# Two query tiles of each attention head take their maximum by pairs of keys

### What does this kernel compute?

```python
def _L0_attn_ref(x, w_qkv, w_proj, b_proj):          # x: 4 x 1024 x 128, 16 heads of 8
    qkv = (x @ w_qkv).reshape(B, L, 3, H, Dh)
    ...
    attn = jnp.einsum('bhid,bhjd->bhij', q, k) * scale
    attn = attn + phi_bias(L)[None, None]
    attn = jax.nn.softmax(attn, axis=-1)
    out = jnp.einsum('bhij,bhjd->bhid', attn, v)
    ...
x = x + 0.5 * _L0_ffn_ref(_layernorm(x), router_w, router_b, w1, b1, w2, b2)
x = x + _L0_attn_ref(_layernorm(x), w_qkv, w_proj, b_proj)
x = x + 0.5 * _L0_ffn_ref(_layernorm(x), router_w, router_b, w1, b1, w2, b2)
```

### Which lines change?

In tiles 1 and 5 of the order of work the second matmul of `score` runs over 64 rows instead of 32, and the queries of its second 32 rows have had their sign turned by GpSimd (`turn_round`). It so makes the difference of the scores of key j and key j+512 with the sign turned: first half less second half. ScalarE writes the relu of minus that, and VectorE takes the maximum over 512 sums, score plus relu, in one `tensor_tensor_reduce`. The other six tiles are reduced as before, but without `negate`; the constant rows of `kbias` take the minus instead.

```diff
--- before.py
+++ after.py
@@ -799,8 +799,9 @@
         maxop, s_mop = g.maxop, g.s_mop
         prob = [g.big[:, s * KT * PBLK:(s + 1) * KT * PBLK] for s in range(2)]
         vst = [m.sb(f"vst{s}", [P, KT, VW]) for s in range(2)]
-        nmax = [m.sb(f"nmax{s}", [P, KT]) for s in range(2)]
+        qmax = [m.sb(f"qmax{s}", [P, KT]) for s in range(2)]
         none = m.sb("none", [P, KT])
+        more, junk = m.sb("more", [P, HALF]), m.sb("junk", [P, HALF])
         mpart = [m.sb(f"mpart{s}", [P, 4, KT], BF16) for s in range(2)]
         mrow = [m.sb(f"mrow{s}", [P, 4 * KT], BF16) for s in range(2)]
         osum = [m.sb(f"osum{s}", [P, HALF]) for s in range(2)]
@@ -811,6 +812,7 @@
         s_one = m.sem("s_one")
         s_s, s_max = m.sem("s_s"), m.sem("s_max")
         s_mp, s_mt = m.sem("s_mp"), m.sem("s_mt")
+        s_less, s_more, s_go = m.sem("s_less"), m.sem("s_more"), m.sem("s_go")
         s_t, s_exp = m.sem("s_t"), m.sem("s_exp")
         s_diag, s_vst = m.sem("s_diag"), m.sem("s_vst")
         s_pv, s_ev = m.sem("s_pv"), m.sem("s_ev")
@@ -845,6 +847,7 @@
 
 
         ORDER = [0, 4, 1, 5, 2, 6, 3, 7]
+        PAIRED = [1, 5]
         TURN = 16 * NBUF
         BANK = [n % 3 for n in range(TURN - 1)] + [1]
         BANK_AGE = [min(a for a in range(1, TURN) if BANK[n - a] == BANK[n]) for n in range(TURN)]
@@ -971,14 +974,16 @@
 
                     b, qt, u = (r + 2) % NBUF, ORDER[n], 2 * (n % 2)
                     if n == 0:
-                        pe.wait_ge(s_mop[b], 64 * filled(q, r, 2))
+                        pe.wait_ge(s_less, i + 3)
                     if later(at, 2, 1) or n >= 2:
                         pe.wait_ge(s_max, 8 * (i + 2) + n - 1)
                     for half in range(2):
-                        lo = 32 * (u + half)
+
+                        both = half == 1 and n in PAIRED
+                        lo, hi = 32 * (u + half - both), 32 * (u + half) + SROWS
                         last = nc.tensor.matmul(psS[n % 2][:, half, :],
-                                                maxop[b][lo:lo + SROWS, 0, qt % 4 * P:(qt % 4 + 1) * P],
-                                                maxop[b][lo:lo + SROWS, 1, :], start=True, stop=True)
+                                                maxop[b][lo:hi, 0, qt % 4 * P:(qt % 4 + 1) * P],
+                                                maxop[b][lo:hi, 1, :], start=True, stop=True)
                     last.then_inc(s_s, 1)
 
                 def gather(p):
@@ -1123,8 +1128,17 @@
                         dve.wait_ge(s_s, 8 * (i + 2) + n + 1)
                         if n == 0 and later(at, 2, 2):
                             dve.wait_ge(s_mp, i + 1)
-                        nc.vector.tensor_reduce(nmax[r % 2][:, qt:qt + 1], psS[n % 2][:], AX.XY, ALU.max,
-                                                negate=True).then_inc(s_max, 1)
+                        if n in PAIRED:
+
+                            dve.wait_ge(s_more, len(PAIRED) * (i + 2) + PAIRED.index(n) + 1)
+                            dve.sem_inc(s_go, 1)
+                            nc.vector.tensor_tensor_reduce(
+                                out=junk[:], in0=psS[n % 2][:, 0, :], in1=more[:], scale=1.0,
+                                scalar=-3.0e38, op0=ALU.add, op1=ALU.max,
+                                accum_out=qmax[r % 2][:, qt:qt + 1]).then_inc(s_max, 1)
+                        else:
+                            nc.vector.tensor_reduce(qmax[r % 2][:, qt:qt + 1], psS[n % 2][:], AX.XY, ALU.max)\
+                                .then_inc(s_max, 1)
             def reciprocals(b):
                 dve.wait_ge(g.s_den_in[b], 16)
                 if b >= 2:
@@ -1260,6 +1274,16 @@
         def _(act):
             def step(i, r, at, q):
                 for n in range(16):
+                    if live(at, 2) and n % 4 == 2 and n // 2 in PAIRED:
+
+                        k = PAIRED.index(n // 2)
+                        act.wait_ge(s_s, 8 * (i + 2) + n // 2 + 1)
+                        if k == 0 and later(at, 2, 1):
+                            act.wait_ge(s_max, 8 * (i + 1) + PAIRED[-1] + 1)
+                        if k > 0:
+                            act.wait_ge(s_max, 8 * (i + 2) + PAIRED[k - 1] + 1)
+                        nc.scalar.activation(more[:], psS[n // 2 % 2][:, 1, :], ACT.Relu, scale=-1.0)\
+                            .then_inc(s_more, 1)
                     if live(at, 0):
                         act.wait_ge(s_t, 16 * i + n + 1)
                         if n == 0 and later(at, 0, 2):
@@ -1301,7 +1325,7 @@
                                                 bias=less[:, s, j:j + 1], scale=rstd[:, s, j:j + 1])
                 last.then_inc(s_xn, 1)
 
-            steps(act, step, -1, 66)
+            steps(act, step, -2, 66)
             for n in range(LEAD, groups):
                 act.wait_ge(s_var, n + 1)
                 nc.scalar.activation(std[:, n % 2, :], var[:, n % 2, :], ACT.Sqrt).then_inc(s_std, 1)
@@ -1313,14 +1337,32 @@
             pool.wait_ge(s_one, 5)
             nc.gpsimd.memset(none[:], 0.0)
 
+            def turn_round(b, age):
+
+
+                pool.drain()
+                pool.wait_ge(s_mop[b], 64 * age)
+                for n in PAIRED:
+                    lo, c = 32 * (2 * (n % 2) + 1), ORDER[n] % 4 * P
+                    tile = maxop[b][lo:lo + SROWS, 0, c:c + P]
+                    nc.gpsimd.tensor_tensor(tile, none[lo:lo + SROWS, 0:1].to_broadcast([SROWS, P]), tile,
+                                            ALU.subtract)
+                    pool.drain()
+                pool.sem_inc(s_less, 1)
+
+            pool.drain()
+            for b in range(2):
+                turn_round(b, 1)
             x = g.xt
             nc.gpsimd.tensor_tensor(x, x, g.bproj[:].unsqueeze(1).to_broadcast([P, NT, D]), ALU.add)
             pool.drain()
             diag = g.const[:, C_DIAG:C_DIAG + KT * P].rearrange("p (k q) -> p k q", q=P)
 
             def step(i, r, at, q):
+                if at == -1:
+                    turn_round(2, 1)
                 if live(at, 1):
-                    mp, nm = mpart[(r + 1) % 2], nmax[(r + 1) % 2]
+                    mp, nm = mpart[(r + 1) % 2], qmax[(r + 1) % 2]
                     pool.wait_ge(s_max, 8 * (i + 2))
                     if later(at, 1, 2):
                         pool.wait_ge(s_mt, i)
@@ -1336,6 +1378,8 @@
                         vst[r % 2][:, :, 0:DH].unsqueeze(1),
                         g.v[:, bass.ds(i, 1), :, :]).then_inc(s_vst, 1)
                     for h in range(2):
+                        if h == 1 and live(at, 3):
+                            turn_round((r + 3) % NBUF, filled(q, r, 3))
                         pool.wait_ge(s_exp, 16 * i + 8 * (h + 1))
                         dst = diag_blocks(prob[r % 2], h)
                         nc.gpsimd.tensor_tensor(dst, dst, diag[:, 4 * h:4 * h + 4, :],
@@ -1460,7 +1504,7 @@
             qbias[3 + a, t] = (-sign).astype(bf16)
             kbias[a * KT + t] = (tile == t).astype(bf16)
             kbias[(3 + a) * KT + t] = np.where(tile == t, part.astype(np.float32), np.float32(0)).astype(bf16)
-    kbias[6 * KT:] = np.ones((2, L), bf16)
+    kbias[6 * KT:] = -np.ones((2, L), bf16)
 
     const = np.zeros((P, C_END), np.float32)
     const[:, C_ID:C_ID + P] = np.eye(P)
```

### What does the profiler show before the change?

One profiled execution on the slowest core, in us unless ns is written; L12 is line 12 of the kernel. 1 busy time (PEld: TensorE's weight loads), 2 busy tenths in 40 slices (PEclk: granted clock), 3 DMA queues, 4 the chain that ended last, 5 costly groups with the idle time before them and its releaser, 6 DMA issues. The chain is left out here.

```text
span 1118.8 us, 36169 instructions
## 1 busy us (share of the span) xinstructions
PE 978.7 (87%) x11663; PEld 547.5 (49%) x11667; DVE 912.5 (82%) x1801; ACT 726.8 (65%) x1573; POOL 358.1 (32%) x468
## 2 busy tenths in 40 slices
PE   5529998584999999999999999999999998639996
PEld 4429998340333333333333333333333346639996
DVE  6448886547999999999999999999999976548885
ACT  1014443461888888888888888888888884224443
POOL 1623444003232322323232323232332323524333
PEclk9999999795999999999999999999999997569998
DMA  9622221685222222222222222222222444622220
GB/s 291 249 67 68 67 66 35 183 278 159 56 70 69 71 73 60 74 69 65 73 60 74 72 61 71 68 70 71 61 75 70 103 106 171 238 73 69 64 68 26
DMA packets 84957, 106.70 MB, mean 95 GB/s; under 512 B 15835, under 2 KB 68065, under 8 KB 84368
## 3 DMA queue, kind: packets, MB, share of 16 engines
q1 hardware_dynamic: 79344, 93.51, 28.4%
q0 software_dynamic: 5568, 12.63, 3.2%
HBM read 74.14 MB, written 36.55 MB: 99 GB/s over the span
## 5 line engine op out<-in xcount | busy, mean ns | idle before, releaser
L1126 DVE TENSOR_REDUCE nmax<-psS 128x1 f32<-128x1024 f32 x512 | 601.3, 1218 | 38.0 <-PE psS L979 34.3
L1269 ACT ACTIVATE big<-psE 128x512 f32<-128x512 f32 x1024 | 553.2, 598 | 100.7 <-PE psE L964 98.1
L964 PE MATMUL psE<-qop,kop 122*32 122x512 bf16 x4096 | 317.8, 384 | 5.0 <-ACT big L1269 3.5
L1341 POOL TENSOR_TENSOR big<-big,const 128x512 f32<-128x512 f32 x128 | 162.6, 1271 | 442.7 <-ACT big L1269 442.7
L997 PE MATMUL psV<-big,vst 128*9 128x256 f32 x4096 | 265.9, 379 | 1.3
L979 PE MATMUL psS<-maxop 32*128 32x512 bf16 x1024 | 176.9, 393 | 27.0 <-DVE nmax L1126 12.1
L997 PEld LDWEIGHTS psV<-big,vst 128*9 128x9 f32 x4096 | 101.5, 90 | 116.0 <-issue 12.4
L964 PEld LDWEIGHTS psE<-qop,kop 122*32 122x32 bf16 x4096 | 90.4, 95 | 131.0 <-ACT big L1269 59.1
L979 PEld LDWEIGHTS psS<-maxop 32*128 32x128 bf16 x1024 | 48.0, 91 | 187.7 <-issue 113.6
L733 ACT ACTIVATE sigb<-psGb,w1sb 128x128 f32<-128x128 f32 x156 | 44.5, 368 | 60.9 <-PE psGb L645 60.9
L733 ACT ACTIVATE siga<-psGa,w1sa 128x128 f32<-128x128 f32 x156 | 44.5, 368 | 60.4 <-PE psGa L645 60.4
(11 more groups left out here) (190 smaller groups left out, 925.2 us busy)
## 6 DMA issues: line engine op xcount, KB each, us to landing
maxop<-qk_parts SPq DMA_DIRECT2D x256, 64.0 KB, 1.9
qop<-qk_parts SPq DMA_DIRECT2D x64, 144.0 KB
kop<-qk_parts SPq DMA_DIRECT2D x64, 144.0 KB
weighted_sums<-osum SPq DMA_DIRECT2D x64, 128.0 KB
qk_parts<-part SPq DMA_DIRECT2D x16, 384.0 KB, 3.6
xsa<-sorted_a SPq DMA_DIRECT2D x39, 128.5 KB, 2.1
xsb<-sorted_b SPq DMA_DIRECT2D x39, 128.5 KB
w1a<-in_w SPq DMA_DIRECT2D x1, 4128.0 KB
```

What stands on the lines that cost most here:

```text
L964: last = nc.tensor.matmul(psE[BANK[turn]][32 * c:32 * c + 32, :], kop[b][0:TROWS, lo:lo + 32], qop[b][0:TROWS, half * HALF:(half + 1) * HALF],
L1126: nc.vector.tensor_reduce(nmax[r % 2][:, qt:qt + 1], psS[n % 2][:], AX.XY, ALU.max, negate=True).then_inc(s_max, 1)
L1269: nc.scalar.activation(prob[r % 2][:, lo:lo + HALF], psE[BANK[16 * (r % NBUF) + n]][:], ACT.Exp).then_inc(s_exp, 1)
L1341: nc.gpsimd.tensor_tensor(dst, dst, diag[:, 4 * h:4 * h + 4, :], ALU.mult).then_inc(s_diag, 1)
```

### How long did it take before?

| | |
|---|---|
| time, median of 3 runs | 1121.63 us (1120.81 to 1123.71) |
| profiled execution | 1120.66 us, span 1118.8 us |
| TensorE (PE) busy | 978.7 us, 87% |
| VectorE (DVE) busy | 912.5 us, 82% |
| ScalarE (ACT) busy | 726.8 us, 65% |
| GpSimd (POOL) busy | 358.1 us, 32% |
| maximum of a tile, on DVE | 512 times, mean 1218 ns |
| exp of half a tile, on ACT | 1024 times, mean 598 ns |

### What did the forecast say?

The prediction took a loop through TensorE and VectorE in the attention stage, 5.01 us per half head, as the bound. The wide matmul's 0.3 to 0.42 us a head added 19 to 27 us, giving 1144 us, range 1121 to 1158.

### What happened to the run time?

Slower: a run takes 3.3% more time than it did.

The changed kernel took 1158.26 us (median of 8 runs, 1156.64 to 1159.88) against 1121.12 us for the kernel before in the same comparison, a ratio of 1.0328 with a 95% interval of 1.0315 to 1.034. It is slower by 37 us, where 22 us had been forecast.

What follows compares the result with a forecast made beforehand.

Steps and rivals of the forecast that it cites:

- What bounds the kernel: Attention stage, 64 heads of about 10.02 us: a loop through TensorE and VectorE, 2.84 + 2.17 = 5.01 us per half head.
- VectorE's saving: Maxima of tiles 1 and 5, outside the loop: about 1.1 us a head saved, which only becomes idle time.
- ScalarE's relus and GpSimd's sign flips: Attention heads: two relus bring ScalarE to about 9.9 us a head, off the loop; flips fall into GpSimd's idle time.
- The loss that was held possible where ScalarE is nearly full: Attention stage, ScalarE 87.8 us busy in 100 us: some loss called possible, no size given.
- The price of the wide matmul: Score of tiles 5 and 1: second matmul must follow the first, sharing its rows; 0.15 to 0.21 us per half head.
- The sum: Score matmuls of tiles 1 and 5: 0.3 to 0.42 us a head added, 19 to 27 us in all.
- The way to the other side: Attention loop: wide matmul free, bank sooner, period bounded by ScalarE at about 9.9 us: 1114 us; chance of faster 0.08.

### Why the direction was right and the loss was larger than forecast

**The main cause.** The changed kernel is 37 us slower mainly because the two score matmuls of a paired tile (tiles 1 and 5) have unlike heights, 32 and 64 rows, and so no longer overlap in TensorE. With this matmul widened and nothing else of the change, the kernel before went from 1119.37 to 1153.21 us, 33.8 of the 37 us; what the other 3 us are stays open. With the matmul put back to 32 rows and all the rest of the change kept, it took 1115.88 us. In the trace the step from the scores of a paired tile to the next matmuls of the logits (the weigh) grew from 0.32 to 0.64 us. This step lies on the loop that sets the pace, twice in each of 64 heads: 128 x 0.32 = 41 us. The attention loop grew by 34.2 us, less than that: in the kernel before a regular head took 10.02 us and the mean was 10.12 us (647.9 us / 64), while after the change the mean, 10.66 us, is that of a regular head. So the longer half head seems to hide some delays that the kernel before shows.

**What bounds the kernel: right, but there are two such loops.** The prediction saw a loop instead of a full engine: scores of tiles 2 and 3, their two maxima, the freed bank, the scores of tile 5, then a weigh, the product with the values (the gather), another weigh, and the next scores, 5.01 us. After the change the loop's other part is 2.84 us as before, to the hundredth, and the added 0.32 us appears in the period one for one (5.33 us). It did not see that a second loop, from the scores of tile 4 over the maxima of tiles 4 and 5 to the scores of tile 7, takes 5.01 us too. With the 64-row matmul in tiles 0 and 4 instead, that loop took 5.32 us and the kernel 1159.0 us.

**VectorE's saving brings nothing: right.** The shorter maxima (0.69 us, and 0.08 us to read the result, instead of 1.22 us) were said to lie outside the loop and to become idle time. The maximum of tile 5 does lie in the second loop, but the first one, without it, is as long and still sets the pace. VectorE's busy time fell by 63 us, from 94 to 80 us in every 100 us of the loop, and with the wide matmul taken out of the change half a head took 5.01 us as before and the gain that was left was 0.3% (1115.88 against 1119.37 us).

**ScalarE's relus and GpSimd's sign flips are off the path: right.** The relu takes 0.50 us from its start to that of the next exp, in the estimated range of 0.45 to 0.54 us, and VectorE waits 0.45 us for it before the paired maximum. Neither lengthens the loop: the kernel of 1115.88 us has both. The loss that was held possible where ScalarE is nearly full did not show in it.

**The price of the wide matmul: mis-sized.** The prediction said that the second matmul spans the rows of the first and must follow it, for 0.15 to 0.21 us per half head. The measured term is 0.32 us. The reason it gave costs 0.21 us: with two 32-row matmuls on the same rows the step was 0.53 us and the kernel took 1139.85 us. But sharing rows isn't what holds here. With the 64-row matmul on rows that the first doesn't touch, the step was 0.63 us and the time 1153.77 us; with both matmuls 64 rows high on different rows it was 0.32 us and 1120.76 us. The change of height keeps the neighbours apart whatever rows they use, and costs about 0.1 us (0.32 less 0.21) more than the lost overlap of two equal ones. The sum was also built on a step of 0.53 us for four overlapping matmuls, which held a wait for a bank; unheld, the four take 0.32 us. At 0.32 us a half head instead of 0.15 to 0.21 the same sum gives 1121.6 + 41 = 1163 us, and with the 34.2 us by which the loop really grew 1156 us; the measured 1158.26 us is just past the top of the range, 1158 us. That it came so near is in part luck: with the right price the prediction's own sum lies 5 us above the range, and what brought the time back, a loop that grew by 34.2 us and not by 41, was not considered in it.

The Trainium skill, page "TensorEngine Tiling (Array Packing)", section "Key Properties", says that changing the tiling mode, and not just the tile, drains TensorE. The runs here agree: after a change between 32 and 64 rows the next matmul started 0.31 to 0.32 us after the one before it, while two of one height on different rows took 0.32 us together, up to the next weigh. The Trainium skill, page "TensorE: Matmul & The Clock Gate", section "Part 3: Packing small matmuls — row/col tiling", has weight loads overlap running matmuls only when the row group differs. The traces here differ from it, and the measurement decides. With two 32-row matmuls on the same rows both weight loads were done within 0.11 us (from 542.06), while the first matmul, begun at 542.07, was in flight; it was the second matmul that came later (the two took 0.60 us, an overlapping pair 0.39 us). With 64 rows beside 32 different ones even the weight load waited, and the step was 0.63 us, so differing rows are not enough for an overlap.

**The way to the other side.** It was said that the time could be 1114 us if the wide matmul cost nothing. The kernel with the matmul back at 32 rows took 1115.88 us, near that figure but not by the way described. The score of tile 5 was to find its bank sooner and the head to fall from 10.02 to about 9.9 us. But that bank is freed by an unshortened maximum, the score still waited for it, and half a head stayed at 5.01 us. What fell was the mean head, from 10.12 to 10.06 us (647.9 to 644.1 us in all), so the nearness is luck.

### What carries over to other kernels?

Small matmuls that overlap by lying on different rows did so here (32 and 64 rows, 512 columns) only while neighbours had one height; one wider matmul among them cost the lost overlap and about 0.1 us more, so keep all of a pair at the same height, or group them by height. Before an engine is relieved, follow the loop through the engines and see whether the instruction to be shortened is on it: here 63 us of VectorE's work went and 0.3% was all that came of it. And where a loop is closed by two buffers, a step that looks idle on one engine may start the other buffer's loop, so moving a cost there need not hide it.

### What did the runs show of the hardware beyond what was expected?

- Two matmuls of 512 columns and 64 rows, on rows 64 to 127 and 0 to 63, overlap as fully as two of 32 rows: 0.32 us from the pair to the next weigh in both cases.
- Four score matmuls of 32 rows on the four parts took 0.32 us in all when nothing held them (549.22 to the weigh at 549.54 in the changed kernel). The 0.53 us of the kernel before, from which the prediction read their overlap, held a wait for the second tile's bank, whose weight loads stand at 543.10 and not beside those at 542.88:

```profile
549.22 0.40 PE L984 MATMUL psS<-maxop 32*128 32x512 bf16 x4
...
549.54 0.63 PE L967 MATMUL psE<-qop,kop 122*32 122x512 bf16 x8
```

- Going up and coming back cost alike: with the wide matmul at tiles 0 and 4 the weight loads of the 32-row, 64-row and next 32-row matmuls stand at 545.55, 545.87 and 546.18 us, 0.32 and 0.31 us apart.
- The kernel with the relu and the paired maximum but 32-row matmuls was 0.3% faster than the one before. Which of its waits gave that stays open.
